# Adjacency cast to bf16 by a load that GpSimd issues, the last layer's normalisation moved to ScalarE, and a new order of steps, in a four-layer graph network

## The chip, the cores and the metric

One core of one Trainium2 chip. The metric is device time in microseconds (us) of one execution of the program. PE is TensorE, DVE is VectorE, ACT is ScalarE, POOL is GpSimd, SP is SyncE.

## What is computed

32 graphs of 512 nodes with 256 features go through four layers. `x` is (32, 512, 256) float32, `adj` is (32, 512, 512) int32 and holds 0 or 1. Cut to what matters:

```python
for layer in (0, 1, 2, 3):
    h = maximum(layernorm(x, axis=-1), 0.0)
    x = x + layer_fn[layer](h, adj)
# layers 0, 1, 3 (attention): Wh = h @ W; e = leaky_relu(src[:, None] + dst[None, :])
#   att = softmax(where(adj > 0, e, NEG_BIG)); out = act(att @ Wh)
#   (layer 1 masks with adj == 0; layer 3 takes the softmax over axis=1 and ends in elu)
# layer 2: two relational convolutions with the masks adj == 1, each ending in elu
```

## The kernel before

The graphs are independent. A graph is in one of four slots (graph b in slot b % 4), and each slot has its own buffers, so up to four to five graphs are in flight at different layers. A graph's 512 nodes are T = 4 tiles of 128 partitions. Products run in a split form (`split3`: high by high, high by low, low by high, three matmuls), so most steps come as a "hi" part on ACT and a "lo" part on DVE or POOL.

Every engine runs a list of steps in a fixed order, which is written out as a table: `PE_PLAN`, `ACT_PLAN`, `DVE_PLAN`, `POOL_PLAN`, `SP_PLAN`. An entry `at:name:i:t` is a step's name, its layer or stage i, and its tile t; `at` only sorts. `steps_of` repeats the list for each graph b with `STARTS[b]` added and sorts. The numbers set the order and nothing else: at run time each instruction waits for semaphores, and an engine takes its steps strictly in that order. Since `STARTS` are equally spaced, the same cycle of steps repeats once a graph.

The steps that matter here, by name:

- `la` (`load_adj`, L243, SP): the graph's adjacency, 1 MB of int32, into `prob` of its slot. It waits for `att_ps`, that is for the last attention product (`pd:3:3`) of the graph that was in the slot before. `lx` loads x, `ou` stores, `td` transposes the mask for layer 3 by DMA, all on SP.
- `mk` (L469, L472, L475, DVE): three masks from the raw adjacency, `pen0` and `pen1` in bf16 and `edge` in 4-byte form, 2048 elements a partition each. They come late in the first layer, in among steps of other graphs.
- `st`, `av` (L481 to L486, DVE): row statistics, mean and variance. `rs` (L327, L330, POOL): variance plus epsilon, then the power -0.5, into the columns `rstd`. `nm` (L498, DVE): subtract the mean, multiply by `rstd`, for two tiles (t) of 256 columns each in one step. Stage i is 0 to 3 for the four layers.
- `tn` (L603, PE): transposes of the normalised tiles. `hi` (L369, ACT) and `lo` (L506, L508, DVE) take them from PSUM.
- `uu` (L547) and `dg` (L539, L542) on DVE belong to the convolution, `on`, `ox` (ACT), `om` (L560, DVE) and `ad` (L348, POOL) to the end of layer 3.

On PE one graph has 12 steps `vl` (6 matmuls of 258 columns), 12 `pd` (12 of 256), 8 `ag` (8 of 256 or 258), 8 `wc` (6 of 512) and 21 groups of four 128-column transposes (10 `tn`, 8 `tr`, 3 `ot`): 280 matmuls of 256 or 258 columns, 48 of 512 and 84 transposes.

Of the kernel before, what the change touches and what calls it, by code (L numbers as in the profile page):

```python
# [60 lines left out]
DVE_PLAN = """
    23.047:st:0:0 27.830:av:0:0 28.377:st:0:1 33.078:av:0:1 42.811:nm:0:0 44.583:nm:0:1 45.120:lo:0:0
    47.244:lo:0:1 47.414:mk:0:0 53.333:mk:1:0 55.880:mk:2:0 70.844:qq:0:0 74.020:qq:0:1 76.271:iv:0:0
    77.526:pl:0:0 79.500:qq:0:2 81.904:pl:0:1 82.677:qq:0:3 84.136:iv:0:1 87.005:pl:0:2 88.885:iv:0:2
    91.535:iv:0:3 92.800:pl:0:3 93.612:st:1:0 93.819:av:1:0 95.116:nm:1:0 98.197:st:1:1 99.340:av:1:1
    99.671:lo:1:0 100.671:nm:1:1 103.683:lo:1:1 109.233:qq:1:0 110.129:qq:1:1 116.174:qq:1:2 117.362:pl:1:0
    123.325:qq:1:3 126.223:iv:1:0 127.661:pl:1:1 128.166:xo:1:0 128.648:iv:1:1 132.932:pl:1:2 133.330:iv:1:2
    133.639:xo:1:1 136.229:st:2:0 136.273:pl:1:3 136.295:xo:1:2 136.470:av:2:0 138.381:iv:1:3 142.350:xo:1:3
    143.738:nm:2:0 144.048:st:2:1 145.094:av:2:1 150.665:nm:2:1 151.519:lo:2:0 155.937:lo:2:1 156.852:yl:0:0
    160.485:yl:0:1 162.239:yl:0:2 163.437:yl:0:3 166.296:dg:0:0 166.801:uu:0:0 166.980:dg:0:1 168.621:uu:0:1  # L70
    170.143:dg:0:2 170.693:cx:0:0 170.754:uu:0:2 171.717:dg:0:3 173.373:uu:0:3 177.119:lo:3:0 178.584:cx:0:1
    186.600:lo:3:1 188.356:yl:1:0 195.594:yl:1:1 201.848:yl:1:2 203.302:yl:1:3 207.109:uu:1:0 212.940:uu:1:1
    217.480:uu:1:2 217.825:uu:1:3 218.204:cx:1:0 219.505:cx:1:1 220.222:st:3:0 223.644:av:3:0 224.647:st:3:1
    225.716:av:3:1 225.761:nm:3:0 227.461:nm:3:1 230.600:lo:4:0 231.015:lo:4:1 242.425:qq:3:0 255.746:qq:3:1
    258.319:iv:3:0 259.362:qq:3:2 272.689:iv:3:1 273.119:qq:3:3 273.444:iv:3:2 275.532:iv:3:3 285.311:om:3:0
    286.633:om:3:1 287.808:om:3:2 289.913:om:3:3
"""
# [637 lines left out]
```

## Time and profile before

| | |
|---|---|
| Time, median of 3 runs | 1849.59 us (1848.77 to 1849.64) |
| Profiled execution: its own time | 1848.1 us |
| Profiled execution: span of its instructions | 1846.3 us, mean granted clock 0.989 |
| Busy: PE, DVE, ACT, POOL | 1768.4, 1759.5, 1525.3, 1028.5 us |

The span runs from the first to the last instruction of the core; the execution's own time is 1.8 us more. PE's busy time counts pipelined matmuls by modelled ends, so two that overlap fill one stretch; the interval from one start to the next tells more. Instruction durations on DVE include time in which the instruction has begun and is held.

### The profile page before, as it was taken

The numbers are of one execution on the slowest core, as the hardware profiler recorded it, in microseconds if no ns is written. First come the engines' busy times: TensorE is split into PE (matmuls) and PEld (weight loads), VectorE is DVE, ScalarE is ACT, GpSimd is POOL, SyncE is SP. The second block draws the span as 40 slices with busy tenths as digits, with TensorE's granted clock in tenths as the row PEclk, the third lists the DMA queues.
The fourth block names the chain that finished last, engine by engine and source line by source line (L and its number), as shares of the span: only waits on it lengthen the run. The fifth ranks groups of instructions, "written<-read, shape, count | busy, mean of one in ns | idle before, by whom it ended". The sixth has DMA issues, their size and how long they took to land.

```text
span 1846.3 us, 39172 instructions
## 1 busy us (share of the span) xinstructions
PE 1768.4 (96%) x13188; PEld 1661.9 (90%) x13188; DVE 1759.5 (95%) x4800; ACT 1525.3 (83%) x3656; POOL 1028.5 (56%) x1425
## 2 busy tenths in 40 slices
PE   4899999999999999999999999999999999999984
PEld 3789999999999999999999999999999999999974
DVE  6799999999999999999999999999999999999873
ACT  4669888889888889988888988888988888988865
POOL 4335556665555665555665555665555665555545
PEclk8999999999999999999999999999999999999997
DMA  5100222102222101222210222211222211211010
GB/s 200 24 12 1 58 58 58 53 15 51 58 58 58 56 27 36 58 58 58 59 35 25 58 58 58 58 36 24 58 59 58 58 37 23 58 58 47 24 24 24
DMA packets 123141, 89.30 MB, mean 48 GB/s; under 512 B 71360, under 2 KB 106176, under 8 KB 122944
## 3 DMA queue, kind: packets, MB, share of 16 engines
q1 hardware_dynamic: 122944, 86.79, 17.6%
q8 instruction: 109, 1.79, 0.4%
q14 instruction: 88, 0.72, 0.1%
HBM read 53.22 MB, written 16.78 MB: 38 GB/s over the span
## 4 chain that ended last, share of the span: by engine, by line
DVE 53%; ACT 24%; PE 10%; POOL 6%; issue 6%; DMA 1%; SPq 0%; DVEq 0%; POOLq 0%; ACTq 0%
DVE prob L498 10%; ACT prob L392 7%; DVE ht_lo L508 7%; ACT prob L396 5%; DVE prob L520 5%; DVE prob L547 4%; DVE prob L552 4%; DVE stats L481 3%; DVE stats L482 3%; DVE prob L535 2%; DVE h L498 2%; POOL pl L338 2%; POOL rstd L330 2%; DVE pen L469 2%; PE ps L567 2%
## 5 line engine op out<-in xcount | busy, mean ns | idle before, releaser
L334 POOL TENSOR_TENSOR ht_lo<-h,ht_hi 128x256 fp32r<-128x256 f32 x384 | 321.5, 841 | 603.6 <-ACT ht_hi L376 577.6
L569 PE MATMUL ps<-ht_hi,pl 128*128 128x256 f32 x1536 | 433.7, 282 | 0.0
L520 DVE CUSTOM_DVE_ANT_0 prob<-prob,pen 128x512 f32<-128x512 f32 x384 | 301.5, 802 | 8.3 <-ACT prob L392 8.2
L569 PEld LDWEIGHTS ps<-ht_hi,pl 128*128 128x128 f32 x1536 | 292.3, 190 | 0.0
L396 ACT ACTIVATE prob<-prob,neg_max 128x512 f32<-128x512 f32 x384 | 284.5, 744 | 1.3 <-DVE neg_max L520 1.1
L392 ACT ACTIVATE prob<-ps,h 128x512 f32<-128x512 f32 x384 | 272.2, 709 | 1.2 <-PE ps L628 1.2
L567 PE MATMUL ps<-wg_hi,ht_hi 128*128 128x258 f32 x768 | 232.5, 303 | 8.8 <-DVE ht_lo L508 6.8
L369 ACT ACTIVATE ht_hi<-ps 128x512 fp32r<-128x512 f32 x320 | 191.6, 608 | 35.3 <-PE ps L603 33.5
L330 POOL TENSOR_TENSOR rstd<-var_eps,half_t 128x2 f32<-128x2 f32 x256 | 207.0, 809 | 20.0
L569 PE MATMUL ps<-wg_hi,ht_lo 128*128 128x258 f32 x768 | 218.2, 284 | 0.0
L498 DVE TENSOR_SCALAR prob<-xs,mean_var,rstd 128x256 f32<-128x256 f32 x384 | 213.8, 596 | 3.9 <-POOL rstd L330 3.5
L568 PE MATMUL ps<-wg_lo,ht_hi 128*128 128x258 f32 x768 | 217.4, 283 | 0.0
L567 PE MATMUL ps<-wc_hi,ht_hi 128*128 128x512 f32 x512 | 212.1, 414 | 2.4 <-DVE ht_lo L506 1.5
L569 PE MATMUL ps<-wc_hi,ht_lo 128*128 128x512 f32 x512 | 202.4, 395 | 0.0
L568 PE MATMUL ps<-wc_lo,ht_hi 128*128 128x512 f32 x512 | 201.3, 393 | 0.0
L338 POOL TENSOR_TENSOR pl<-prob,edge 128x512 fp32r<-128x512 f32 x128 | 166.6, 1302 | 60.5 <-ACT edge L386 57.0
L603 PE MATMUL ps<-ident,prob 128*128 128x128 f32 x1024 | 156.7, 276 | 18.7 <-DVE prob L498 13.5
L508 DVE SCALAR_TENSOR_TENSOR ht_lo<-ps,ht_hi 128x512 fp32r<-128x512 f32 x256 | 166.6, 669 | 7.3 <-ACT ht_hi L369 7.2
L684 PE MATMUL ps<-ht_hi,edge 128*128 128x256 f32 (+1 forms) x1024 | 169.8, 288 | 1.8 <-DVE ht_lo L533 1.4
L373 ACT ACTIVATE h<-ps 128x258 f32<-128x258 f32 x384 | 144.1, 402 | 31.9 <-PE ps L569 31.6
L636 PE MATMUL ps<-ident,prob 128*128 128x128 f32 x1024 | 155.6, 275 | 8.7 <-ACT prob L396 5.9
L567 PE MATMUL ps<-ht_hi,edge 128*128 128x256 f32 x512 | 148.6, 290 | 15.7 <-POOL ht_lo L334 15.7
(90 smaller groups left out, 5627.3 us busy)
## 6 DMA issues: line engine op xcount, KB each, us to landing
prob<-adj SPq DMA_DIRECT2D x32, 1024.0 KB, 5.3
xs<-x SPq DMA_DIRECT2D x32, 512.0 KB, 4.1
out<-xs SPq DMA_DIRECT2D x32, 512.0 KB, 4.3
pen<-pen SPq DMA_TRANSPOSE x128, 3.3
tprob<-L_gnn_a SPq DMA_DIRECT2D x2, 256.0 KB, 8.0
prob<-L_gnn_w_root SPq DMA_DIRECT2D x2, 256.0 KB, 7.7
prob<-L_gnn_w_rel SPq DMA_DIRECT2D x2, 256.0 KB, 7.0
tprob<-L_gnn_W SPq DMA_DIRECT2D x1, 256.0 KB, 3.9
```

The source lines that it names most:

```text
L330: pool.tensor_tensor(rstd[s][:, two], var_eps[s][:, two], half_t[:], ALU.pow)\
L334: pool.tensor_tensor(ht_lo[s][:, t, :], h[s][:, t, 0:D], ht_hi[s][:, t, 0:D].bitcast(F32), ALU.subtract).then_inc(whl_ready[s], 1)
L338: pool.tensor_tensor(pl[s][:, t, :], prob[s][:, t, :], edge[s][:, t, :].bitcast(F32), ALU.subtract).then_inc(pl_ready[s], 1)
L369: act.activation(ht_hi[s][:, 2 * t:2 * t + 2, 0:D], ps[s][:, t, :].rearrange("p (q d) -> p q d", q=2), ACT.Copy if i == 3 else ACT.Relu).t ...
L392: act.activation(prob[s][:, t, :], ps[s][:, 0, :], ACT.Prelu, scale=1.0, alpha=SLOPE, bias=h[s][:, t, OWN:OWN + 1]).then_inc(leaky_ready[s ...
L396: act.activation(prob[s][:, t, :], prob[s][:, t, :], ACT.Exp, scale=-1.0, bias=neg_max[s][:, t:t + 1], accum_out=row_sum[s][:, t:t + 1])\
L498: nm = dve.tensor_scalar((normal if i else first_normal)(s, q), xb(s, n)[:, q, :], mean_var[s][:, q, 0:1], rstd[s][:, q:q + 1], ALU.subtra ...
L508: dve.scalar_tensor_tensor(out=ht_lo[s][:, two, :], in0=full, scalar=0.0, in1=hi, op0=ALU.max, op1=ALU.subtract).then_inc(htl_ready[s], 1)
L520: dve.tensor_tensor_reduce(prob[s][:, t, :], prob[s][:, t, :], penalties[s][:, t, :], -1.0, -LOWEST, ALU.add, ALU.min, neg_max[s][:, t:t + ...
L567: pe.matmul(acc, lh, rh, start=(j == 0), stop=False)
L568: pe.matmul(acc, lh, rl, start=False, stop=False)
L569: mm = pe.matmul(acc, ll, rh, start=False, stop=(j == len(pairs) - 1))
```

## The change

Three edits and a new order.

1. The adjacency is loaded by POOL (`load_adj`, L302) with a type change on the way, from int32 in memory to bf16 on chip: `adj_cast` is the first half of the bytes of `prob`. In the steady state `la` stands in `POOL_PLAN`; the first three loads are issued by POOL before its steps, the fourth after step `cl:3`. The three `mk` instructions read bf16.
2. `nm` of stage 3 moves from DVE to ACT: one activation a tile, Identity with `rstd` as the factor and `neg_shift` as the shift, both columns. DVE gets `nb`, -mean times rstd for two tiles, 128 x 2 elements.
3. The transposes' landing is counted in `out_stored` instead of `adj_in`.
4. All five tables have new numbers.

```diff
-        def adj_raw(s):
-            return prob[s][:].bitcast(I32)
+        def adj_cast(s):
+            return prob[s][:, 0:2, :].bitcast(BF16).rearrange("p q (t j) -> p (q t) j", j=N)
...
-            def load_adj(s, n):
-                sp.dma_start(adj_raw(s), adj[SLOTS * n + s].rearrange("(t p) j -> p t j", p=P))\
-                    .then_inc(adj_in[s], DMA)
...
+            def load_adj(s, n):
+                pool.dma_start(adj_cast(s), adj[SLOTS * n + s].rearrange("(t p) j -> p t j", p=P))\
+                    .then_inc(adj_in[s], DMA)
+
+            for s in range(SLOTS - 1):
+                load_adj(s, 0)
             for s, n, what, i, t in steps_of(POOL_PLAN, POOL_PREPARE):
-                if what == "lo3":
+                if what == "la" and n:
+                    pool.wait_ge(att_ps[s], 12 * n)
+                    load_adj(s, n)
+                elif what == "lo3":
...
+                    if i == 3:
+
+                        pool.wait_ge(w3_ready, 2)
+                        pool.wait_ge(wc_ready, 4)
+                        load_adj(3, 0)
...
+                elif what == "nm":
+
+                    act.wait_ge(x_ready[s], 16 * n + 4 * (i - 1) + 2 * t + 2)
+                    act.wait_ge(shift_ready[s], 2 * n + t + 1)
+                    for q in (2 * t, 2 * t + 1):
+                        nm = act.activation(normal(s, q), xb(s, n)[:, q, :], ACT.Identity, scale=rstd[s][:, q:q + 1],
+                                            bias=neg_shift[s][:, q:q + 1])
+                    nm.then_inc(xn_ready[s], 1)
...
-                    dve.wait_ge(adj_in[s], DMA * (5 * n + 1))
-                    dve.tensor_scalar(pen0[s][:], adj_raw(s), 0.0, MASKED, ALU.is_le, ALU.mult)\
+                    dve.wait_ge(adj_in[s], DMA * (n + 1))
+                    dve.tensor_scalar(pen0[s][:], adj_cast(s), 0.0, MASKED, ALU.is_le, ALU.mult)\
                         .then_inc(masks_ready[s], 1)
...
+                elif what == "nb":
+                    dve.wait_ge(rs_ready[s], 16 * n + 4 * i + 2 * t + 2)
+                    dve.scalar_tensor_tensor(out=neg_shift[s][:, two], in0=mean_var[s][:, two, 0], scalar=-1.0,
+                                             in1=rstd[s][:, two], op0=ALU.mult, op1=ALU.mult).then_inc(shift_ready[s], 1)
...
-    39.244:rs:0:0 43.357:rs:0:1 71.215:wl:0:0 71.502:wl:0:1 72.137:wl:0:2 72.211:wl:0:3 85.091:ad:0:0
+    17.568:la:0:0 23.225:rs:0:0 24.834:rs:0:1 41.618:wl:0:0 47.721:wl:0:1 48.754:wl:0:2 50.597:wl:0:3
```

Where the steps stand now. The first place is the load of the adjacency in the middle of the program, at a moment when slot 1 changes its graph. In the kernel before it stands in SP's queue, between the transposes of one graph and the store of another. In the changed kernel POOL's queue holds it, at the same moment for slot 1. `rstd_2` belongs to the graph in slot 2 that enters layer 3, `rstd_1` to the new graph of slot 1:

```order
L329 TENSOR_TENSOR var_eps_2<-mean_var_2,eps_t 128x2 [waits mv_ready_2]
L332 TENSOR_TENSOR rstd_2<-var_eps_2,half_t 128x2 [waits rs_ready_2]
L303 DMA prob_1<-adj 128x4x512 [waits att_ps_1]
L350 TENSOR_TENSOR xs_4<-xs_4,tprob_1 128x256 [waits elu_ready_1]
L329 TENSOR_TENSOR var_eps_1<-mean_var_1,eps_t 128x2 [waits mv_ready_1]
L332 TENSOR_TENSOR rstd_1<-var_eps_1,half_t 128x2 [waits rs_ready_1]
```

The same stretch of POOL's queue in the kernel before:

```order
L348 TENSOR_TENSOR xs_4<-xs_4,tprob_1 128x256 [waits elu_ready_1]
L327 TENSOR_TENSOR var_eps_2<-mean_var_2,eps_t 128x2 [waits mv_ready_2]
L330 TENSOR_TENSOR rstd_2<-var_eps_2,half_t 128x2 [waits rs_ready_2]
L348 TENSOR_TENSOR xs_4<-xs_4,tprob_1 128x256 [waits elu_ready_1]
L327 TENSOR_TENSOR var_eps_1<-mean_var_1,eps_t 128x2 [waits mv_ready_1]
L330 TENSOR_TENSOR rstd_1<-var_eps_1,half_t 128x2 [waits rs_ready_1]
```

The load now stands behind `rs:3:1` of slot 2 and ahead of one addition and `rs:0:0` of slot 1; before, POOL had no load there. The second place is DVE at the same moment. Before (`prob_2` is the last layer's normalised tile of slot 2, `h_1` the first layer's of slot 1):

```order
L485 BN_AGGR mean_var_2<-stats_2 128x2
L486 BN_AGGR mean_var_2<-stats_2 128x2
L498 TENSOR_SCALAR prob_2<-xs_0,mean_var_2,rstd_2 128x256 x2
L560 SCALAR_TENSOR_TENSOR tprob_1<-tprob_1,ps_1 128x256
L508 SCALAR_TENSOR_TENSOR ht_lo_0<-ps_0,ht_hi_0 128x512
L498 TENSOR_SCALAR prob_2<-xs_0,mean_var_2,rstd_2 128x256 x2
L560 SCALAR_TENSOR_TENSOR tprob_1<-tprob_1,ps_1 128x256
L539 TENSOR_SCALAR degree_3<-ps_3 128x1
L542 RECIPROCAL inv_degree_3<-degree_3 128x1
L498 TENSOR_SCALAR h_1<-xs_3,mean_var_1,rstd_1 128x256 x2
```

In the changed kernel:

```order
L496 BN_AGGR mean_var_2<-stats_2 128x2
L522 SCALAR_TENSOR_TENSOR ht_lo_0<-ps_0,ht_hi_0 128x512
L499 SCALAR_TENSOR_TENSOR neg_shift_2<-mean_var_2,rstd_2 128x2
L574 SCALAR_TENSOR_TENSOR tprob_1<-tprob_1,ps_1 128x256
L553 TENSOR_SCALAR degree_3<-ps_3 128x1
L556 RECIPROCAL inv_degree_3<-degree_3 128x1
L495 BN_AGGR mean_var_1<-stats_1 128x2
L496 BN_AGGR mean_var_1<-stats_1 128x2
L574 SCALAR_TENSOR_TENSOR tprob_1<-tprob_1,ps_1 128x256
L491 BN_STATS stats_1<-xs_3 128x6
L492 BN_STATS stats_1<-xs_3 128x6
L561 SCALAR_TENSOR_TENSOR prob_3<-ps_3,inv_degree_3,prob_3 128x256
```

and, after two small instructions that repeat,

```order
L553 TENSOR_SCALAR degree_3<-ps_3 128x1
L556 RECIPROCAL inv_degree_3<-degree_3 128x1
L512 TENSOR_SCALAR h_1<-xs_3,mean_var_1,rstd_1 128x256 x2
```

Both pairs for `prob_2` are gone from DVE, `nb` stands ahead (L499), and the statistics that POOL's `rs:0:0` of slot 1 needs (`mean_var_1`) now stand just ahead of the first pair for `h_1` (L512). From there on to the mask instruction of slot 1 the two kernels hold nearly the same instructions. ACT holds the two pairs for `prob_2` now, between its steps for slots 0 and 1. On SP the order of `ou`, `lx` and `td` relative to each other is as before.

## Rows read from the trace of the kernel before

**Rows 1.** The page, busy time of each engine over the span

```profile
PE 1768.4 (96%) x13188; PEld 1661.9 (90%) x13188; DVE 1759.5 (95%) x4800; ACT 1525.3 (83%) x3656; POOL 1028.5 (56%) x1425
```

**Rows 2.** Stretch, its us, busy us (x count) of PE, PEld, DVE, ACT, POOL

```profile
400.00:1600.00 1200.00, 1190.38 (x8982) 1124.29 (x8982) 1189.39 (x3244) 1029.76 (x2483) 692.79 (x958) 1.00 0.19 50
```

**Rows 3.** SP timeline, loads of adj: start us, us; first and last of 25

```profile
302.47 0.37 SPq L243 DMA_DIRECT2D prob<-adj  x1
...
1623.70 0.37 SPq L243 DMA_DIRECT2D prob<-adj  x1
```

**Rows 4.** PE timeline: start us, us, line, operation, tiles

```profile
903.53 0.39 PE L569 MATMUL ps<-wc_hi,ht_lo 128*128 128x512 f32 x1
903.76 0.28 PE L567 MATMUL ps<-ht_hi,edge 128*128 128x256 f32 x1
903.88 0.28 PE L568 MATMUL ps<-ht_lo,edge 128*128 128x256 f32 x1
...
905.89 0.60 PE L603 MATMUL ps<-ident,prob 128*128 128x128 f32 x4
906.25 0.37 PE L567 MATMUL ps<-ht_hi,edge 128*128 128x256 f32 x1
```

**Rows 5.** DVE by line and form: count, busy us, mean ns, idle before

```profile
L481 DVE BATCH_NORM_STATS2 stats<-xs 128x6 f32<-128x256 f32 x256 | 105.2, 411 | 7.1 <-DMA xs<-x 4.5 <-POOL xs L345 1.3 <-POOL xs L342 1.2
L472 DVE TENSOR_SCALAR pen<-prob 128x2048 bf16<-128x2048 int32 x32 | 53.2, 1662 | 0.0
L469 DVE TENSOR_SCALAR pen<-prob 128x2048 bf16<-128x2048 int32 x32 | 40.0, 1250 | 0.0
```

**Rows 6.** DVE, line L498: count, duration ns min/median/max

```profile
L498 DVE TENSOR_SCALAR prob<-xs,mean_var,rstd x384: 375/408/1354, 41.2 to 1813.9; 128x256 f32<-128x256 f32 x192
```

**Rows 7.** All engines timeline, the DVE rows of two L498 pairs

```profile
906.27 0.94 DVE L498 TENSOR_SCALAR prob<-xs,mean_var,rstd 128x256 f32<-128x256 f32 x2
...
908.06 0.89 DVE L498 TENSOR_SCALAR prob<-xs,mean_var,rstd 128x256 f32<-128x256 f32 x2
```

**Rows 8.** DVE timeline, the 10 us behind them

```profile
908.88 0.42 DVE L560 SCALAR_TENSOR_TENSOR tprob<-tprob,ps 128x256 f32<-128x256 f32 x1
909.22 0.15 DVE L539 TENSOR_SCALAR degree<-ps 128x1 f32<-128x1 f32 x1
909.41 0.16 DVE L542 RECIPROCAL inv_degree<-degree 128x1 f32<-128x1 f32 x1
909.49 1.20 DVE L498 TENSOR_SCALAR h<-xs,mean_var,rstd 128x256 f32<-128x256 f32 x2
910.61 0.48 DVE L547 SCALAR_TENSOR_TENSOR prob<-ps,inv_degree,prob 128x256 f32<-128x256 f32 x1
...
912.83 1.87 DVE L508 SCALAR_TENSOR_TENSOR ht_lo<-ps,ht_hi 128x512 fp32r<-128x512 f32 x3
...
917.56 1.22 DVE L469 TENSOR_SCALAR pen<-prob 128x2048 bf16<-128x2048 int32 x1
```

**Rows 9.** POOL timeline, the same place

```profile
907.74 0.74 POOL L348 TENSOR_TENSOR xs<-xs,tprob 128x256 f32<-128x256 f32 x1
908.44 0.24 POOL L327 TENSOR_TENSOR var_eps<-mean_var,eps_t 128x2 f32<-128x2 f32 x1
908.76 0.75 POOL L330 TENSOR_TENSOR rstd<-var_eps,half_t 128x2 f32<-128x2 f32 x1
```

**Rows 10.** SP timeline, the same place; transposes x4

```profile
907.95 0.37 SPq L243 DMA_DIRECT2D prob<-adj  x1
...
914.96 6.16 SPq L294 DMA_TRANSPOSE pen<-pen  x4
```

**Rows 11.** The page, issues of adj: KB each, median us to landing

```profile
prob<-adj SPq DMA_DIRECT2D x32, 1024.0 KB, 5.3
```

**Rows 12.** ACT by line and form, one reading a factor column

```profile
L379 ACT ACTIVATE h<-h,inv_sum 128x256 f32<-128x256 f32 x128 | 64.7, 505 | 0.0
```

**Rows 13.** PE timeline at the start: idle before <-releaser

```profile
13.84 1.12 PE L579 MATMUL ps<-ident,h 128*128 128x128 f32 x4 [5.21 <-DMA tprob<-L_gnn_a]
```

More of the change, by code:

```diff
@@ new lines @@
+    45.178:pr:0:0 45.466:wh:0:1 45.525:pr:0:1 45.954:wh:0:2 46.978:ex:0:0 48.649:wh:0:3 50.525:pr:0:2
+    50.992:tp:0:0 51.561:ex:0:1 52.156:pr:0:3 55.163:tp:0:1 56.906:ex:0:2 57.652:ro:0:0 61.930:tp:0:2
+    62.718:ex:0:3 65.814:ro:0:1 66.847:tp:0:3 68.807:ro:0:2 71.905:ro:0:3 74.585:hi:1:0 76.864:hi:1:1
+    79.377:cp:1:0 80.034:cp:1:1 81.041:wh:1:0 83.142:wh:1:1 83.766:cp:1:2 85.779:wh:1:2 86.494:cp:1:3
+    87.625:pr:1:0 87.646:wh:1:3 88.581:pr:1:1 90.341:pr:1:2 91.974:ex:1:0 98.923:ex:1:1 98.981:tp:1:0
@@ L85 @@
+    100.203:wl:1:1 102.379:wl:1:2 102.637:wl:1:3 120.228:rs:2:0 128.983:rs:2:1 197.241:ad:2:0 197.242:ad:2:1
+    199.225:ad:2:2 199.226:ad:2:3 199.571:rs:3:0 201.647:rs:3:1 237.482:lp:3:0 246.267:lp:3:1 252.277:lp:3:2
+    253.033:wl:3:0 253.034:wl:3:1 254.017:wl:3:2 254.354:lp:3:3 257.756:wl:3:3 261.300:ad:3:0 263.273:ad:3:1
+    268.582:ad:3:2 271.032:ad:3:3
 """
 SP_PLAN = """
-    0.000:lx:0:0 46.337:la:0:0 190.473:td:3:0 299.203:ou:3:0
+    0.000:lx:0:0 214.313:td:3:0 280.490:ou:3:0
 """
@@ L272, in _ @@
                     .then_inc(wc_in, DMA)
-            load_adj(2, 0)
             load_x(3, 0)
-            sp.wait_ge(w3_ready, 2)
-            sp.wait_ge(wc_ready, 4)
-            load_adj(3, 0)
             for s, n, what, i, t in steps_of(SP_PLAN):
-                if what == "la" and n:
-                    sp.wait_ge(att_ps[s], 12 * n)
-                    load_adj(s, n)
-                elif what == "lx" and n:
+                if what == "lx" and n:
                     last_use = SLOTS * n + s - INPUTS
@@ L287, in _ @@
                     else:
-                        sp.wait_ge(out_stored[last_use % SLOTS], DMA * (last_use // SLOTS + 1))
+                        sp.wait_ge(out_stored[last_use % SLOTS], DMA * 5 * (last_use // SLOTS + 1))
                     load_x(s, n)
@@ L294, in _ @@
                         sp.dma_start_transpose(pen1[s][:, :, q * P:(q + 1) * P], pen0[s][:, q, :])\
-                            .then_inc(adj_in[s], DMA)
+                            .then_inc(out_stored[s], DMA)
                 elif what == "ou":
@@ L300, in _ @@
             for s in range(SLOTS):
-                sp.wait_ge(out_stored[s], DMA * (B // SLOTS))
+                sp.wait_ge(out_stored[s], DMA * 5 * (B // SLOTS))
         @block.gpsimd
@@ L517, in _ @@
                         else:
-                            dve.wait_ge(adj_in[s], DMA * (5 * n + 5))
+                            dve.wait_ge(out_stored[s], DMA * (5 * n + 4))
                     dve.wait_ge(leaky_ready[s], 12 * n + 4 * g + t + 1)
```

108 lines of the change are left out of this document (49 added, 59 removed).

## The prediction

> **What bounds the kernel now.** I read the busy times of the span first [rows 1]: PE 96% and DVE 95% busy, ACT 83%, POOL 56%. Two engines look full, so the next view is the middle of the program alone: from 400 to 1600 us DVE is busy 1189.4 of 1200 us, PE 1190.4, ACT 1029.8, POOL 692.8 [rows 2]. One graph takes as long as the loads of its adjacency lie apart. From 302.47 to 1623.70 us there are 25 loads, so 1321.23 / 24 = 55.05 us a graph [rows 3]. Per graph that makes DVE 1189.4 / 1200 x 55.05 = 54.56 us, ACT 47.2 and POOL 31.8. DVE idles 0.49 us a graph.
>
> PE's busy time can't be read the same way, since its matmuls overlap. I take intervals from start to start where PE waits for nothing: a 512-column matmul 0.23 us, one of 256 columns 0.12 us (twelve in a row come to 0.118), a group of four transposes 0.36 us [rows 4]. With the counts of a graph: 280 x 0.118 + 48 x 0.23 + 21 x 0.36 = 33.0 + 11.0 + 7.6 = 51.6 us. So PE has 3.4 us of hidden slack a graph, and DVE 0.5. DVE is the bound, PE stands close behind. Whatever is taken from DVE is worth its full price down to about 52 us a graph, and nothing below.
>
> **DVE loses 2.5 us a graph.** The normalisation of the last layer is two pairs. The line's median is 408 ns and its longest 1354 [rows 6], so its mean over all stages misleads; I take the two pairs that are removed, at their place: 0.94 and 0.89 us, 1.83 together [rows 7]. `nb` adds two instructions on two columns. None stands in the trace; the nearest are other small ones of 0.15 us [rows 8], so +0.30. Bounds: 0.2 to 0.5 us for both.
>
> The masks read bf16 for int32. The two that write bf16 take 1.25 and 1.66 us for 2048 elements [rows 5]. Against 408 ns for 256 elements that is (1250 - 408) / 1792 = 0.47 ns an element, 0.96 us of streaming. No row shows the instruction with both sides in two bytes. Bounds: no gain, and half the streaming for all three, 1.44 us. I take half for the two where both sides shrink, 2 x 0.48 = 0.96, and nothing for `edge`, which still writes four bytes.
> Net: -1.83 + 0.30 - 0.96 = -2.49. DVE's work becomes 52.07 us, with today's idle 0.49 a period of 52.56, about 1 us above PE's 51.6.
> The Trainium skill (VectorE: DVE Perf Modes, The perf-mode tier table) gives 1227 ns for 2048 fp32 elements in SBUF and 693 ns for bf16; by it each of the two would save 0.53 us and the sum would be -2.6. The trace agrees with its first figure (1.25 us) and cannot show the second.
>
> **ACT takes the work and has room.** Four activations of 256 columns, with a factor and a shift in columns. With the factor alone one takes 505 ns [rows 12]; I take 0.6, so 2.4 us. ACT goes from 47.2 to 49.6 of a period near 53, so I cost it nothing. Without that cover it would be 2.4 us a graph. What could be late next is `tn` of stage 4 on PE, behind ACT's queue.
>
> **POOL's hold is the price.** On SP an issue costs 0.37 us [rows 10] and blocks nobody that matters. POOL must issue it between `rs:3:1` and the next `ad`, `rs:0:0`, and whatever time it holds POOL (call it X) comes ahead of `rs:0:0`, for which DVE waits at `nm:0:0` (L512). Before the load POOL waits for `pd:3:3`. The product's readers run before the last `om` (908.88 [rows 8]), and SP issued at 907.95 [rows 10], 0.9 us ahead of it; `rs:3:1` ends only about 0.5 us ahead, so that wait should be over.
> From the statistics that start `rs:3:1` to `nm:0:0` DVE now has a `lo` 0.60 (three start in 1.8), two `nb` less one 0.15, two `om` 0.34 each, two `dg` 0.27 each, two aggregates 0.17 each, the statistics 0.67 (411 ns each [rows 5], less overlap), `uu` 0.42, by start-to-start times of rows 8 and nearest kinds: 3.4 us. POOL in that time has two `rs` of 1.07 (908.44 to 909.51), one `ad` of 0.70 [rows 9], and X: 2.84 + X. So X is hidden up to about 0.5 us, and above that DVE stalls X - 0.5 us in every graph.
> X is in no row. From below it is 0.37 us, SP's issue; from above 5.3 us, if POOL were held until the load has landed [rows 11]. Between them lies the issue of a transfer in many short pieces, SP's transposes: 6.16 us for four, 1.54 each [rows 10]. I take X = 1.5, as the one nearest in kind (512 rows of 2 KB). The stall is then 1.0 us, and the period 52.56 + 1.0 = 53.6 us.
> The landing itself: the mask came 917.56 - 908.88 = 8.7 us behind the last `om` [rows 8], and the instructions between are nearly the same in the new order. With the load 0.5 us ahead of that `om`, there are 9.2 us for X and the landing. 5.3 + 1.5 is hidden.
>
> **The rest of the new order.** Counting the transposes in another semaphore changes no wait, and I cost it at nothing; on SP `ou`, `lx`, `td` keep their sequence and only lose the load between them, which there waited for `pd:3:3`. The other moves only exchange which of two ready steps goes first; as DVE idles 0.49 us a graph now, that is all they can give back, and I allow as much as 0.5 us for what they may cost. I take zero.
>
> **Start.** PE waited until 13.84 us for the second weights and vectors [rows 13]. Now three adjacencies come from a second queue at the same time, not one in SP's order. Before, one adjacency stood ahead of them in SP's order; if the two queues share evenly, as much from the second queue as from the first (2 MB) lands ahead, 1 MB more than before. 1 MB takes 5.3 us alone, its own latency in it [rows 11]; I take half, +2.6 us (0 to 5). I change nothing at the end, where a chain of single steps runs.
>
> **Sum.** 31 x (55.05 - 53.6) = 45.0 us saved, less 2.6: -42.4. The profiled execution's own time is 1848.1 us, so 1805.7; the median of the runs is 1.5 us above it: 1807 us.
>
> **Rivals.**
> *X is small.* POOL's issue costs 0.4 to 0.8 us like an SP one, and the halved masks come true. Then the period is 52.1 to 52.7 and PE takes over; at 52.3 the time is 1849.6 - 85 + 2.6 = 1767 us. For it: the hold on SP is 0.37. Against: PE would have to run almost without a gap. Chance 0.17.
> *The gain is there but is half eaten elsewhere.* With PE at 51.6, DVE at 52.1 and ACT at 49.6, three engines in fixed orders wait for each other; or the bf16 masks gain nothing (+0.96). Period 54.3 to 54.9, time 1828 to 1848, in the middle 1837. For it: the two shown are as close as that. Against: DVE ran at 99.1% beside PE at 94%. Chance 0.15.
> *POOL is held long, and the kernel is slower.* The place is the load in POOL's queue, and the point is X = 3.0 us, where 52.56 + X - 0.5 reaches 55.05. At X = 4 the period is 56.1 and the time 1849.6 + 32 + 2.6 = 1884 us. For it: DVE's instructions that work from SBUF to SBUF with one source are held beside POOL's (L498 between 375 and 1354 ns [rows 6], L472 1.66 for L469's 1.25 [rows 5]); if the same hold meets POOL while it issues, X grows by up to one such instruction or pair, 1.2 us [rows 8]: 2.7 us, just short of the point. Against: it needs more than one such meeting in each graph. Chance 0.16.
> Beside this stands a rule of the Trainium skill (SBUF — State Buffer, "The DVE blocks DMA trap"): a DMA issued from POOL needs descriptors that POOL writes through the port pair it shares with DVE, and starves while DVE runs in a two-port mode; it advises SP or ACT instead. It quotes about 620 ns growing to 3100. By that factor of five, an estimate from the page, X would be 7.5 us and the kernel some 140 us slower. Loads issued by SP alone cannot show it here.
> *The load lands late.* Behind 9.2 us the mask waits and with it DVE, as `lo:0:1` and the first scores of the graph before stand behind it. At 12 us it costs 2.8 us a graph on top: 56.4, time 1894 us. It is slower from 10.7 us on. Chance 0.04.
> *My forecast*, a period of 52.8 to 54.2 us, 1782 to 1825 us, has 0.48.
>
> **How the numbers follow.** The range takes the forecast, the two milder rivals (0.48 + 0.17 + 0.15) and the near edge of the long hold, X up to 3.2: 1762 to 1856 us. Faster or slower by over 0.2%, 3.7 us, is what a measurement of this kernel can tell from no change. Of the half-eaten case 0.03 and of the long hold 0.02 fall within it: same 0.05, faster 0.48 + 0.17 + 0.12 = 0.77, slower 0.14 + 0.04 = 0.18.
>
> **What the new profile would show.** Loads of adj 53.6 us apart. L512 x384 in all, 128 on `h`, 256 on `prob`; L479 and L482 near 0.75 us where they run alone, L485 still 1.21. L374 on ACT at 0.6 us. An issue on POOL of 1.5 us, and behind it DVE idle of 1.0 us a graph at L512 `h`, released by POOL `rstd`. DVE's busy time down by 32 x 2.5 = 80 us to near 1680, ACT's up by 77 to near 1600. It is wrong if POOL's issue is 3 us or more, if the bf16 masks keep their time, or if DVE's idle moves to waits for ACT or PE.

## The result, and the profile after

The changed kernel takes 1838.1 us (median of four runs, 1837.2 to 1839.1) against 1849.5: a ratio of 0.9939, 95% interval 0.9924 to 0.9953. That is 11.4 us faster, where 42 were forecast. The profiled execution took 1837.2 us.

The page after, busy time of each engine and the chain by engine [rows 1]:

```profile
PE 1765.2 (96%) x13188; PEld 1657.1 (90%) x13188; DVE 1678.6 (91%) x4736; ACT 1575.6 (86%) x3784; POOL 1035.8 (56%) x1457
PE 56%; ACT 25%; DVE 14%; issue 4%; POOL 1%; DMA 1%; SPq 0%; POOLq 0%; DVEq 0%; ACTq 0%
...
prob<-adj POOLq DMA_DIRECT2D x32, 512.0 KB, 5.6
```

The same stretch as [rows 2]:

```profile
400.00:1600.00 1200.00, 1194.58 (x9044) 1126.23 (x9043) 1142.57 (x3230) 1071.82 (x2590) 701.60 (x987) 1.00 0.20 40
```

The loads of the adjacency on POOL's timeline, first and last of 25 [rows 3]:

```profile
300.37 0.82 POOL L303 DMA_DIRECT2D prob<-adj  x1 [0.15 <-issue]
...
1613.13 0.82 POOL L303 DMA_DIRECT2D prob<-adj  x1 [0.15 <-issue]
```

VectorE gave up what was forecast: 1678.6 us busy, 80.9 less. But a graph now takes (1613.13 - 300.37) / 24 = 54.70 us where it took 55.05. VectorE idles 57.4 us in the middle 1200, 2.62 us a graph; it idled 0.49. So the work went away and the time stayed, as waits. Nearly half of them stand behind GpSimd's `rstd` (waits from 400 to 1600 us: total, times, longest):

```profile
DVE prob L512 <- POOL rstd L332: 14.7, 22, 0.7
DVE neg_shift L499 <- POOL rstd L332: 11.3, 22, 0.5
```

Most of the rest, 26.7 us, are waits for ScalarE and TensorE (9.2 + 6.2 + 3.5 and 7.8). The changed instructions, by line and form over the whole program:

```profile
L512 DVE TENSOR_SCALAR prob<-xs,mean_var,rstd 128x256 f32<-128x256 f32 x256 | 170.3, 705 | 22.5 <-POOL rstd L332 22.5
L512 DVE TENSOR_SCALAR h<-xs,mean_var,rstd 128x256 f32<-128x256 f32 x128 | 71.8, 601 | 1.1 <-POOL rstd L332 1.1
L374 ACT ACTIVATE prob<-xs,neg_shift,rstd 128x256 f32<-128x256 f32 x128 | 69.7, 592 | 4.5 <-DVE neg_shift L499 3.1
L485 DVE TENSOR_SCALAR edge<-prob 128x2048 fp32r<-128x2048 bf16 x32 | 39.0, 1218 | 0.0
L303 POOL DMA_DIRECT2D prob<-adj x32 | 26.2, 818 | 6.7 <-issue 5.4 <-PE ps L583 0.7 <-POOL wc_lo L318 0.6
L479 DVE TENSOR_SCALAR pen<-prob 128x2048 bf16<-128x2048 bf16 x32 | 22.1, 692 | 0.7 <-DMA prob<-adj 0.7
L482 DVE TENSOR_SCALAR pen<-prob 128x2048 bf16<-128x2048 bf16 x32 | 21.9, 684 | 0.0
L499 DVE SCALAR_TENSOR_TENSOR neg_shift<-mean_var,rstd 128x2 f32<-128x2 f32 x64 | 9.7, 152 | 17.5 <-POOL rstd L332 17.5
```

**Where the time sits: rings of waits.** Followed back over one graph, the chain of waits comes to the same instruction again, one period earlier. Its pieces then add up to the period. Before, at the places where it changes engine (start us, us, what):

```profile
886.89 0.08 DVE neg_max L520
...
920.07 0.63 ACT prob L417
...
934.46 0.74 POOL ht_lo L334
...
937.79 0.41 DVE prob L535
...
940.32 0.30 PE ps L603
...
941.96 0.08 DVE neg_max L520
```

VectorE has 33.2 us of it, ScalarE 14.4, GpSimd 3.3, VectorE again 2.5 and TensorE 1.6: 55.07. VectorE was not the bound by itself; its part was 35.7 us of the 55. After:

```profile
903.59 0.02 ACT h L383
...
917.92 0.55 ACT ht_hi L379
...
918.49 0.60 DVE ht_lo L520
...
925.95 0.61 DVE pl L570
...
926.61 0.66 PE ps L650 x4
...
937.48 0.48 PE ps L701 x4
937.96 0.44 PE ps L650 x4
...
940.77 0.23 PE ps L581
...
958.19 0.02 ACT h L383
```

ScalarE 14.9 us, VectorE 8.1, TensorE 31.6: 54.60. The last rows also show TensorE's true prices: on the chain four transposes take 0.44 us, where the prediction had 0.36. From the start of the group to the start of the next matmul it is 0.36, but that matmul then takes 0.20 us to its successor instead of 0.12, as in the kernel before from 906.25 [rows 4] on:

```profile
906.45 0.28 PE L568 MATMUL ps<-ht_lo,edge 128*128 128x256 f32 x1
```

### The profile page after: what moved, and what is told of

Same layout as the page of the kernel before. It is cut to its first block, busy times and chain, and to the rows that moved or that the text cites. A ratio compares the mean times of both kernels' runs of the same rounds, so it can differ in the third digit from the quotient of the medians.

```text
span 1834.9 us, 39300 instructions
## 1 busy us (share of the span) xinstructions
PE 1765.2 (96%) x13188; PEld 1657.1 (90%) x13188; DVE 1678.6 (91%) x4736; ACT 1575.6 (86%) x3784; POOL 1035.8 (56%) x1457
## 4 chain that ended last, share of the span: by engine, by line
PE 56%; ACT 25%; DVE 14%; issue 4%; POOL 1%; DMA 1%; SPq 0%; POOLq 0%; DVEq 0%; ACTq 0%
PE ps L581 14%; PE ps L583 13%; PE ps L582 13%; ACT ht_hi L379 5%; DVE prob L534 5%; ACT prob L402 4%; PE ps L650 4%; PE ps L698 4%; ACT prob L406 4%; PE ps L701 4%; ACT h L383 4%; PE ps L617 3%; ACT ht_hi L386 2%; DVE edge L485 2%; DVE pl L570 2%
## 5 line engine op out<-in xcount | busy, mean ns | idle before, releaser
L336 POOL TENSOR_TENSOR ht_lo<-h,ht_hi 128x256 fp32r<-128x256 f32 x384 | 308.5, 813 | 455.5 <-ACT ht_hi L386 447.2
L534 DVE CUSTOM_DVE_ANT_0 prob<-prob,pen 128x512 f32<-128x512 f32 x384 | 312.4, 825 | 11.6 <-ACT prob L402 11.5
L581 PE MATMUL ps<-wg_hi,ht_hi 128*128 128x258 f32 x768 | 237.9, 310 | 4.6 <-DVE ht_lo L522 4.4
L581 PE MATMUL ps<-wc_hi,ht_hi 128*128 128x512 f32 x512 | 207.8, 406 | 2.5 <-DVE ht_lo L520 1.1
L332 POOL TENSOR_TENSOR rstd<-var_eps,half_t 128x2 f32<-128x2 f32 x256 | 194.9, 761 | 20.1
L512 DVE TENSOR_SCALAR prob<-xs,mean_var,rstd 128x256 f32<-128x256 f32 x256 | 170.3, 705 | 22.5 <-POOL rstd L332 22.5
L522 DVE SCALAR_TENSOR_TENSOR ht_lo<-ps,ht_hi 128x512 fp32r<-128x512 f32 x256 | 172.5, 674 | 11.6 <-ACT ht_hi L379 11.3
L698 PE MATMUL ps<-ht_hi,edge 128*128 128x256 f32 (+1 forms) x1024 | 178.0, 296 | 2.0 <-DVE ht_lo L547 1.1
L701 PE MATMUL ps<-ht_lo,edge 128*128 128x256 f32 x1024 | 162.7, 281 | 0.0
```

Of the source, the lines that this page charges most:

```text
L336: pool.tensor_tensor(ht_lo[s][:, t, :], h[s][:, t, 0:D], ht_hi[s][:, t, 0:D].bitcast(F32), ALU.subtract).then_inc(whl_ready[s], 1)
L534: dve.tensor_tensor_reduce(prob[s][:, t, :], prob[s][:, t, :], penalties[s][:, t, :], -1.0, -LOWEST, ALU.add, ALU.min, neg_max[s][:, t:t + ...
L581: pe.matmul(acc, lh, rh, start=(j == 0), stop=False)
L698: pe.matmul(ps[s][:, t % 2, 0:wide], edge[s][:, j, t * P:(t + 1) * P], ht_hi[s][:, j, 0:wide], start=(j == 0), stop=False)
L701: mm = pe.matmul(ps[s][:, t % 2, 0:D], edge[s][:, j, t * P:(t + 1) * P], ht_lo[s][:, j, :], start=False, stop=(j == T - 1))
```

## The experiments

The period given with each run is that from the seventh graph's `edge` mask to the 28th's, by 21 (before 55.05, changed 54.70). The kernel before, run again beside each group of experiments, took 1848.2 to 1849.4 us.

### Order and edits apart

**The new order alone**: the kernel before with the new tables.

```diff
-SP_PLAN ... 46.337:la:0:0
+SP_PLAN ... 17.568:la:0:0      (int32, by SyncE)
-DVE 225.761:nm:3:0 227.461:nm:3:1
+DVE 199.571:nm:3:0 202.343:nm:3:1   and all other new times
```

> The new order alone: the code of the kernel before (adjacency as int32 issued by SP, the last layer's normalisation on DVE at the places of the two shift steps) in the new tables. Theory A, PE is the floor: measured by steps, PE needs 53.5 us a graph in both kernels (a group of four transposes costs 0.44 us there, not 0.36), DVE had 54.56 and was the bound by 1 us; the new order cannot help a full DVE, so the period stays at 55.0 or worse, time 1846 to 1865 us. Rival B, the order made the gain: 1838 us. Rival C, the order costs and the edits hide it: over 1865 us.

Measured: 1857.1 us (ratio 1.0053, 1.0036 to 1.0070), period 55.35. The order by itself costs 8 us. VectorE waits 26.0 us for `rstd` from 400 to 1600 us here too, with no load in GpSimd's queue.

**Both edits in the old order.**

```diff
+POOL 43.357:rs:0:1 46.337:la:0:0
+DVE 225.761:nb:3:0 227.461:nb:3:1
+ACT 225.761:nm:3:0 227.461:nm:3:1
```

> Both edits in the old order: cast load issued by POOL behind the second pair of its first layer's rstd, shift column on DVE and normalisation on ACT where DVE had it. Theory A: DVE loses 2.5 us a graph, PE becomes the floor, the period falls from 55.05 to 53.8 to 54.7, time 1811 to 1840 us. Rival B, the order made the gain and the edits alone nothing: 1846 to 1852 us. Rival C, the order costs: under 1830 us, well below the changed kernel.

Measured: 1878.8 us (1.0163, 1.0148 to 1.0178), 30 us slower: a miss. Its waits from 400 to 1600 us name a place (total, times, longest):

```profile
ACT prob L374 <- DVE neg_shift L499: 54.9, 22, 2.5
DVE tprob L574 <- ACT tprob L440: 42.7, 22, 1.9
```

ScalarE stands at `nm:3:0` until VectorE's `nb` has come. `ox:3:2` is queued behind it, and VectorE's `om:3:2` waits for that. So each engine waits for the other in turn, in every graph.

**The same, ScalarE's `nm:3:0` behind `ox:3:2`**, and **the load edit alone** in the old order (without `nb` and ScalarE's `nm`).

```diff
-ACT 225.761:nm:3:0
+ACT 225.972:nm:3:0
```

> Both edits in the old order as in the run of 1878.8 us, with one of ScalarE's steps moved: nm:3:0 stands two steps later, behind on:3:2 and ox:3:2 of the graph ahead. In that run ScalarE waited 2.48 us a graph at nm:3:0 for VectorE's nb step, and VectorE then 1.94 us at om:3:2 for ox:3:2, which stood behind it. Theory I, this wait is the 30 us (0.97 us a graph): 1815 to 1850 us. Theory K, the hand-over VectorE to ScalarE comes late for TensorE's transposes wherever it stands, and another wait takes its place: 1860 to 1880 us.

> The kernel before with the load edit alone, in the old order: GpSimd issues the adjacency cast to bf16 behind its second rs step, and everything else stays, the last normalisation on VectorE too. VectorE loses 0.96 us a graph of mask time and was the bound there. Theory I, it was the hand-over of the normalisation to ScalarE that cost 30 us when both edits stood in the old order, and the load edit is sound alone: 0.4 to 0.96 us a graph less than before, 1819 to 1837 us. Theory J, GpSimd's hold or the late landing did it: 1860 to 1880 us.

Measured: 1856.4 us (1.0042, 1.0027 to 1.0057), so moving one step by two places gave back 22 of the 30 us; the wait was real, though the run ended 6 us above the expected range. The load edit alone: 1867.5 us (1.0101, 1.0086 to 1.0117), a miss. Its timeline at the load:

```profile
918.76 0.82 POOL L303 DMA_DIRECT2D prob<-adj  x1
918.81 3.07 DVE L512 TENSOR_SCALAR h<-xs,mean_var,rstd 128x256 f32<-128x256 f32 x2
...
919.61 0.75 POOL L350 TENSOR_TENSOR xs<-xs,tprob 128x256 f32<-128x256 f32 x1
...
920.31 1.41 POOL L336 TENSOR_TENSOR ht_lo<-h,ht_hi 128x256 fp32r<-128x256 f32 x2
...
922.02 0.63 PE L617 MATMUL ps<-ident,h 128*128 128x128 f32 x4 [1.00 <-DVE h L512]
```

Two passes of 0.40 us (the step is `nm:0:0`, called nm:0:1 in an expectation below) take 3.07 us while GpSimd works without a gap, and TensorE waits 1.00 us for them; at the same step before they took 1.20 [rows 8]. TensorE has this wait 17 times from 400 to 1600 us, 17.2 us in all.

**The load edit alone, `la` three steps later**, and **the norm edit alone** in the old order (adjacency in int32 from SyncE, ScalarE's `nm:3:0` at the later place).

```diff
-POOL 46.337:la:0:0
+POOL 56.500:la:0:0     (behind ad:3:3, wl:1:0, wl:1:1)
```

> The load edit alone in the old order (1867.5 us), with GpSimd's la step three steps later, behind ad:3:3, wl:1:0 and wl:1:1, where GpSimd then has 3.7 us idle. In that run one pass of VectorE's normalisation (step nm:0:1), 0.40 us elsewhere, took 2.21 us, while the load's issue, an add and two subtractions ran on GpSimd back to back. Theory N, VectorE's normalisation gets no turn while GpSimd's queue is unbroken, so the load's 0.82 us cost about that much of VectorE's and TensorE's time a graph, and the masks' 0.96 us come out once it has moved: 1830 to 1852 us. Theory O, the order simply can't use VectorE's free time, and the load's place does not matter: 1860 to 1870 us.

> The kernel before with the normalisation edit alone: nb on VectorE, nm:3 on ScalarE at the later place (behind ox:3:2), the adjacency in int32 from SyncE as before, the old order. Both edits in this place took 1856.4 us. Theory N: without GpSimd's issue of the load the old order loses nothing to it, and VectorE still sheds 1.5 us a graph; the price is the later hand-over: 1828 to 1848 us. Theory P, the hand-over is what costs: 1850 to 1862 us.

Measured: 1891.5 us (1.0228, 1.0212 to 1.0243), the slowest of all. The load now lands late for its mask, in 28 of 32 graphs:

```profile
L479 DVE TENSOR_SCALAR pen<-prob 128x2048 bf16<-128x2048 bf16 x32 | 25.3, 792 | 49.9 <-DMA prob<-adj 49.9
```

The passes on `h` fell from 865 to 613 ns on average, so the hold behind the load did go; what it costs in time this run can't say, as the late landing covers it. The norm edit alone: 1857.6 us (1.0044, 1.0029 to 1.0059), period 55.22, inside theory P's range. By itself this edit costs the old order 8 us.

**Each edit taken back from the changed kernel**: `nm:3` on VectorE at `nb`'s places; the load in int32 by SyncE.

```diff
-ACT 201.611:nm:3:0 203.779:nm:3:1      -DVE nb:3:0, nb:3:1
+DVE 199.571:nm:3:0 202.343:nm:3:1
```
```diff
-POOL 17.568:la:0:0
+SP 17.568:la:0:0
```

> The changed kernel with the last layer's normalisation back on DVE in the place of the shift steps, everything else kept. DVE gets 1.5 to 2 us a graph more, of the 2.6 us that it idles. Theory A: DVE is then at about 53.6 to 54 us, level with PE; 1838 to 1850 us. Rival D, DVE is the bound in the changed kernel too: 1838 + 31 x 1.5 = 1885 us or more. Rival E, ACT's new work is what costs: under 1834 us.

> The changed kernel with the adjacency loaded by SP as int32 again, normalisation on ACT kept. DVE's two bf16 masks cost 0.6 us more each, POOL loses the issue of 0.82 us a graph that stands ahead of rstd. Theory A: DVE stays about 1.4 us below the period, so 1836 to 1844 us. Rival D, DVE is the bound: 1838 + 31 x 1.1 = 1872 us. Rival F, POOL's issue ahead of rstd sets the cycle: 1838 - 31 x 0.5 = 1822 us or less.

Measured: 1843.7 us (0.9974, 0.9964 to 0.9983) and 1847.7 us (0.9995, 0.9985 to 1.0004). So in the new order the normalisation is worth 5.6 us and the load 9.6, each with the other in place. With the load taken back the two waits for `rstd` are the same 14.7 and 11.3 us as with it: they belong to the new order, not to the load. All eight together, in us:

```
edits            old order   new order
none               1849.5      1857.1
load alone         1867.5      1843.7
norm alone         1857.6*     1847.7
both               1856.4*     1838.1    (* ScalarE's nm:3:0 at the later place)
```

Taken alone, each edit is a loss in the old order and a gain in the new one, and the new order is a loss without them. With the normalisation moved already, the load changes the old order by 1 us only.

### What sets the 54.70 us

**TensorE lighter**: eight matmuls of 512 columns a graph left out, one of three product terms in the second graph convolution, 1.86 us; in the changed kernel and in the kernel before. **VectorE heavier**: one more mask pass of 0.69 us a graph in the changed kernel.

```diff
 for j, (lh, ll, rh, rl) in enumerate(pairs):
     pe.matmul(acc, lh, rh, start=(j == 0), stop=False)
-    pe.matmul(acc, lh, rl, start=False, stop=False)
+    if not light:
+        pe.matmul(acc, lh, rl, start=False, stop=False)
```
```diff
+dve.tensor_scalar(spare, adj_cast(s), 1.0, None, ALU.is_equal)
 dve.tensor_scalar(edge[s][:], adj_cast(s), 1.0, None, ALU.is_equal)
```

> The changed kernel with less work on PE: in the second convolution's product the term of high activations by low weights is left out, 8 matmuls of 512 columns a graph, 8 x 0.232 = 1.86 us (the output loses that term's precision). Theory A, PE is the floor: the period falls by 1.0 to 1.86 us, time 1780 to 1807 us. Rival D or E, DVE or ACT is the bound: 1830 to 1838 us.

> The kernel before with the same 8 matmuls a graph left out. Theory A: DVE bounds it at 54.56 of 55.05 us, so at most 0.5 us a graph comes back, 1834 to 1849 us. Rival G, PE was the bound before already: 1849 - 31 x 1.5 = 1803 us or less.

> The changed kernel with one more DVE instruction a graph, a mask of 2048 bf16 elements into a free half of the buffer, ahead of the edge mask, 0.69 us. Theory A: DVE idles 2.6 us a graph, so 1836 to 1844 us. Rival D, DVE is the bound: 1838 + 31 x 0.65 = 1858 us.

Measured: 1833.8 us (0.9916, 0.9901 to 0.9931), 4 us less than the changed kernel where theory A had 31 or more: A falls. Before, 1845.4 (0.9980, 0.9971 to 0.9989). VectorE heavier: 1839.4 (0.9948, 0.9931 to 0.9964), 1.3 us more for 22 us of work, which is within the noise. Neither engine's load alone sets the period.

**ScalarE lighter** by 1.18 us a graph (one of each two normalising passes left out), and **ScalarE and TensorE lighter** (the second convolution's term left out as well).

```diff
-for q in (2 * t, 2 * t + 1):
+for q in (2 * t + 1,):
     nm = act.activation(
```

> The changed kernel with one of the two passes of each ScalarE normalisation step left out (two instructions of 0.59 us a graph, 1.18 us; the last layer's input is then partly stale, so the output is another). Theory G, a closed chain through three engines sets the period of 54.70 us: TensorE from 926.6 to 958 us, ScalarE without a gap from there to 973, VectorE to 981.4, then TensorE again. The two normalisation steps stand at the head of ScalarE's part, so shortening them shortens the ring, down to what TensorE needs alone (53.5 us a graph): 0.6 to 1.18 us a graph less, 1801 to 1820 us. Theory H, ScalarE's work is hidden and only TensorE with the waits of its own sets the period: 1834 to 1840 us.

> The changed kernel with both left out: the 1.18 us a graph of ScalarE's normalisation (as the run on ScalarE alone) and the 1.86 us a graph of TensorE's second convolution (one of its three product terms). TensorE alone brought 4.3 us. Theory G, the ring: with ScalarE's part shorter too, TensorE's floor is no longer near, and the two together bring more than the sum of the two alone: 1.5 to 2.2 us a graph, 1770 to 1792 us. Theory H, ScalarE hidden: as TensorE alone, 1830 to 1836 us.

Measured: 1836.2 us (0.9932, 0.9917 to 0.9947) and 1831.5 (0.9909, 0.9893 to 0.9926). The first leaves the period at 54.73, and its interval overlaps that of the changed kernel. The single ring of theory G falls as well.

**TensorE lighter in the first convolution**, inside TensorE's part of the ring, and **ScalarE lighter inside the ring** (four `pr` passes on a quarter of their columns, 1.6 us).

```diff
-wc_hi[i][:, k, :], wc_lo[i][:, k, :]) for k in range(K)], i)
+wc_hi[i][:, k, :], wc_lo[i][:, k, :]) for k in range(K)], not i)
```
```diff
-act.activation(prob[s][:, t, :], ps[s][:, 0, :], ACT.Prelu,
+cols = slice(0, N // 4 if i == 1 else N)
+act.activation(prob[s][:, t, cols], ps[s][:, 0, cols], ACT.Prelu,
```

> The changed kernel with the same eight matmuls of 512 columns a graph (1.86 us) left out of TensorE as before, but in the first graph convolution (steps wc:0:0 to wc:0:3) instead of the second; the output is less exact. Theory L, a ring of waits sets the period: TensorE from the last tr step that waits for VectorE (926.6 us in the trace) to the transposes that feed ScalarE (957 us), then ScalarE, then VectorE. The first convolution lies inside TensorE's part of the ring, the second one ahead of it, in the stretch where TensorE waits for VectorE anyway, which is why it brought only 4.3 us. So here the work counts nearly in full: 1.0 to 1.86 us a graph, 1780 to 1808 us. Theory M, TensorE's load is hidden wherever it stands: 1830 to 1836 us.

> The changed kernel with 1.6 us a graph of ScalarE's work left out inside its part of the ring: the second attention's four pr steps over a quarter of their columns (0.58 us each now, about 0.18 us then; the rest of the scores stays stale, so the output is another). Theory L, the ring: all four steps stand between the transposes that start ScalarE's part (902.3 us in the trace) and VectorE's take-over (914.7), so the period falls until TensorE's own need of 53.5 us a graph ends it: 0.8 to 1.2 us a graph, 1799 to 1814 us. Theory M, ScalarE is hidden: 1834 to 1839 us, as when its normalisation was lightened.

Measured: 1836.6 us (0.9933, 0.9913 to 0.9952), 1.5 us less with a period of 54.75, no difference that counts; and 1851.5 us (1.0008, 0.9999 to 1.0018), 13 us **more** for less work. Both expectations of ring L miss. The chains say why. With TensorE's long part shortened, another ring is in force:

```profile
917.42 0.60 DVE ht_lo L520
...
940.89 0.64 PE ps L618 x4
...
941.56 0.60 ACT ht_hi L379
...
943.52 0.74 POOL ht_lo L336
...
945.76 0.75 DVE prob L512
...
951.01 0.39 PE ps L581
...
957.13 0.02 ACT h L383
...
972.20 0.60 DVE ht_lo L520
```

VectorE 23.5, TensorE 0.7, ScalarE 2.0, GpSimd 2.2, VectorE 5.2, TensorE 6.1, ScalarE 15.1: 54.8 us, as long as the one that was cut. It holds only 6.8 us of TensorE. In the slower run the period is 55.26, and on its ring stands a pass of VectorE that meets a GpSimd subtraction. Slower run, then the changed kernel, at the same step (it is `cx`, the elu behind a convolution, on 512 columns; an expectation below calls it om:3:2):

```profile
915.07 0.74 POOL L336 TENSOR_TENSOR ht_lo<-h,ht_hi 128x256 fp32r<-128x256 f32 x1 [1.21 <-ACT ht_hi L386]
915.16 1.19 DVE L567 SCALAR_TENSOR_TENSOR prob<-prob 128x512 f32<-128x512 f32 x1
```
```profile
964.40 0.68 DVE L566 SCALAR_TENSOR_TENSOR prob<-prob 128x512 f32<-128x512 f32 x1
964.62 1.06 POOL L336 TENSOR_TENSOR ht_lo<-h,ht_hi 128x256 fp32r<-128x256 f32 x1 [1.53 <-ACT ht_hi L386]
```

Whichever begins first runs its length, the other waits inside its own time. ScalarE, finished earlier, let the subtraction go first, and VectorE paid 0.51 us a graph, which is near the 13 us that the run lost (31 x 0.51 = 16).

**GpSimd lighter**: its twelve `wl` subtractions on 2 of 256 columns. Then with TensorE lighter in both convolutions (3.72 us), and with ScalarE's `pr` as in the slower run.

```diff
-pool.tensor_tensor(ht_lo[s][:, t, :], h[s][:, t, 0:D], ht_hi[s][:, t, 0:D].bitcast(F32),
+pool.tensor_tensor(ht_lo[s][:, t, 0:2], h[s][:, t, 0:2], ht_hi[s][:, t, 0:2].bitcast(F32),
```

> The changed kernel with GpSimd's twelve wl subtractions a graph (0.73 to 1.2 us each) done on 2 of their 256 columns, so the low parts of the products are left out and the output is another; the steps, their order and their signals stay. GpSimd is busy only 58% of the time. Theory Q: VectorE's passes that meet a GpSimd operation are held by it (0.68 us becomes 1.23, 0.40 becomes 0.82), in all 5.2 us a graph; in VectorE's part of the ring (918.5 to 926.6 us) two of these holds of 0.55 us come from wl steps, and more in the rings behind it. Lightening the least busy engine then brings more than lightening TensorE by 1.86 us or ScalarE by 1.6: about 1.1 us a graph, to TensorE's own need of 53.5 us: 1798 to 1815 us. Theory R, GpSimd is off the path and its holds are hidden: 1832 to 1839 us.

> The run before this one, and TensorE lighter by 3.72 us a graph (both graph convolutions without one of three product terms). Theory Q: with GpSimd's holds gone the rings through VectorE are about 1 to 2 us shorter than TensorE's need, so part of TensorE's relief counts as well: 1750 to 1795 us. Theory R: 1828 to 1836 us.

> The run with ScalarE's four pr steps lightened, which was 13 us slower than the changed kernel (1851.5), with GpSimd's wl steps lightened too. Theory S: that run was slow by one hold of 0.52 us at om:3:2 beside a wl step, and the hold is gone here, so the time is no longer above that of the run with GpSimd alone lightened: within 5 us of it or below. Theory T, it was slow for another reason (TensorE's order, a wait on stale scores): it stays 8 to 15 us above the run with GpSimd alone lightened.

Measured: 1815.0 us (0.9815, 0.9801 to 0.9830), 1778.8 (0.9623, 0.9607 to 0.9639) and 1812.6 (0.9804, 0.9789 to 0.9818). Relief of the engine that is busy 56% brings 23 us, where relief of TensorE, 96% busy, had brought 1.5 to 4. With it, TensorE's relief brings 36 more, and ScalarE's no longer harms. The results lie where theories Q and S put them. GpSimd lighter, from 400 to 1600 us, then its L534 and the changed kernel's in that stretch, and its loads, 25 intervals apart:

```profile
400.00:1600.00 1200.00, 1198.26 (x9156) 1142.67 (x9155) 1101.77 (x3266) 1077.73 (x2620) 585.05 (x1003) 1.00 0.21 41
```
```profile
L534 DVE CUSTOM_DVE_ANT_0 prob<-prob,pen 128x512 f32<-128x512 f32 x264 | 176.4, 681 | 1.5
```
```profile
L534 DVE CUSTOM_DVE_ANT_0 prob<-prob,pen 128x512 f32<-128x512 f32 x264 | 215.0, 826 | 0.0
```
```profile
294.45 0.82 POOL L303 DMA_DIRECT2D prob<-adj  x1 [0.80 <-PE ps L583]
...
1646.82 0.83 POOL L303 DMA_DIRECT2D prob<-adj  x1 [1.56 <-issue]
```

No L534 of that stretch is held any more (0.69 us at most), the chain of waits from 860 to 980 us is TensorE alone, and the period is (1646.82 - 294.45) / 25 = 54.09 us. TensorE's own need is that or a little less: about 0.25 us a graph of it still goes to one group of transposes that comes late (0.63 us for 0.44, and an idle moment ahead of it).

The run relieves VectorE in two ways. Its time inside held instructions (each above the quickest tenth of its kind, 400 to 1600 us) falls from 5.2 to 2.1 us a graph, and the 26.0 us of waits for `rstd` are gone. How the 23 us divide between these two, and the earlier low parts for TensorE, no run separates.

No run beat the changed kernel with its whole work done; a real version would have to spare GpSimd's subtractions or keep them away from VectorE's passes.

## Why the prediction was wrong, step by step

- **The full price, and TensorE's slack: the step that failed.** "Whatever is taken from DVE is worth its full price down to about 52 us", and behind it "PE has 3.4 us of hidden slack a graph". Of 2.49 us taken from VectorE 0.35 came. Its work became 52.08 us a graph (1142.57 / 1200 x 54.70), where the sum had 52.07; what the sum had wrong is the idle time, 0.49 kept and 1.0 of new stall, where 2.62 came. And TensorE needs 53.8 to 54.09 us, not 51.6: groups of transposes 0.44 for 0.36 (21 x 0.08 = 1.7), the 280 shorter matmuls 0.120 for 0.118 (about 0.5). The slack was 0.96 to 1.25 us, so no relief of VectorE could bring more than 30 to 39 us, and the forecast period of 53.6 was out of reach. I had measured the group up to the first matmul behind it, and not that matmul's own delay.
- **"DVE is the bound."** Its 54.56 busy us were half an answer. In them lie 5.4 us by which its instructions ran longer than the quickest tenth of their kind, each time beside one of GpSimd's, and the ring ran through three other engines.
- **VectorE's loss of 2.49 us**: right as a total, 80.9 us against 80, and `nb` at 152 ns (0.15) and `edge` at 1218 (1.21) too. In its two large terms luck helped: the masks gave (40.0 + 53.2 - 22.1 - 21.9) / 32 = 1.54 us a graph for 0.96, as they take 692 and 684 ns and one of them had been held before, and the normalisation (213.8 - 170.3) / 32 = 1.36 for 1.83, as the pairs that stayed are held longer (705 ns on average for 596).
- **ScalarE's 0.6 us**: right, 592 ns, though its busy time rose by 50 us and not by 77. That it has room: it idles 5.8 us a graph, but not in its part of the ring.
- **GpSimd's hold, X = 1.5**: too high, 0.82 us in every load of the steady part. A stall behind `rstd` of 1.2 us a graph was there (22.5 us in all at L512 on `prob` and 17.5 at `nb`), near the forecast 1.0, but by luck: it is on `prob` and not on `h`, and it is the same 26.0 us from 400 to 1600 without the load. By the trap of the Trainium skill (SBUF — State Buffer, SBUF: two separate sides, on "The DVE blocks DMA trap") X would have been 7.5 us, an estimate from its factor of five; the trace does not agree, with 0.82 us and a landing in 5.6 for 5.3.
- **The rival that X is small**, chance 0.17: its conditions came true, X at 0.82 and the masks halved, and its 1767 us did not. The hold was not what stood between the kernel and its gain.
- **The landing**: hidden, 0.7 us in all at L479. In the old order, three steps later, it was not.
- **The rest of the order at zero**: wrong. Alone it costs 8 us, it brings the stall behind `rstd`, and it decides the sign of both edits taken alone.
- **The start, 2.6 us**: at most a third of it. TensorE's wait for the second weights ended 1.45 us later (15.29 for 13.84), within the range of 0 to 5; the seventh graph's `edge` mask starts 1.2 us earlier than before (317.4 for 318.6), where six shorter periods alone would make 2.1. 31 x (55.05 - 54.70) = 10.9 of the 11.4 us lie in the steady part, 0.5 at both ends together.
- **The rival with chance 0.15**, that the gain is eaten by "three engines in fixed orders" waiting for each other, period 54.3 to 54.9, is what came; I had held it down because VectorE ran at 99.1%. One of the prediction's own signs of being wrong, idle time that moves to waits for ScalarE or TensorE, is there with 26.7 of 57.4 us.

## What to carry to other kernels

Before pricing the relief of a busy engine, follow the chain of waits back until it meets itself one period earlier: only what lies on that ring counts, and only down to the next ring. In this tightly packed schedule the next ring was within 0.2 us (54.60 and 54.78), and an order and its edits had to be judged together. Take a TensorE floor from a run in which TensorE alone is the chain, or price each group with the delay of its successor.

## What the runs showed of the hardware

- VectorE and GpSimd hold each other. A VectorE pass with two sources in SBUF (L534, 0.68 us) takes 1.23 beside a GpSimd operation; a normalising pass (0.40) takes 0.82. The Trainium skill (SBUF — State Buffer, SBUF: two separate sides) calls the shared ports an exclusive lock, taken by whichever starts first; the two traces of `cx` agree. What I had not expected is that VectorE gets no turn between GpSimd's back-to-back instructions: with the load edit alone in the old order, the second of the two passes on `h` took 2.21 us, until the third of them had ended.
- Relief of the least busy engine was worth the most here, 23 us. The hold seems to absorb work too, which is an inference: with one mask pass of 0.69 us more, L534's mean fell from 826 to 775 ns, 12 passes a graph, 0.61 us.
- A load of 1 MB cast to bf16 on its way held GpSimd for 0.82 us (0.75 to 0.94 over the 32 issues) and landed in 5.6 us in the middle.
